# Second attention: the sums of the probabilities behind the third round of values, and straight programs on all engines

**Profiler page.** One profiled execution on the slowest core, in us unless ns is written; L12 is line 12 of the kernel. 1 busy time (PEld: TensorE's weight loads), 2 busy tenths in 40 slices (PEclk: granted clock), 3 DMA queues, 4 the chain that ended last, 5 costly groups with the idle time before them and its releaser, 6 DMA issues. The chain is left out here.

```text
span 2267.9 us, 54293 instructions
## 1 busy us (share of the span) xinstructions
PE 1900.0 (84%) x18758; PEld 830.3 (37%) x18758; DVE 1651.5 (73%) x2981; ACT 1222.3 (54%) x2345; POOL 1145.3 (51%) x686
## 2 busy tenths in 40 slices
PE   6467653999999956948997999999999999999975
PEld 3257531222222234633442333333333333333324
DVE  8932565787777655444656888988889888898857
ACT  5321151777777710215662666666666666666655
POOL 8532540000000036331000888888888888888877
PEclk9778776799999966978997999999999999999995
DMA  1210055111111041136886222222222222222201
GB/s 45 48 28 2 0 157 147 35 41 36 34 42 34 19 144 51 52 100 203 284 285 187 61 73 77 76 71 64 74 76 76 72 65 73 76 76 74 64 6 42
DMA packets 239495, 179.62 MB, mean 79 GB/s; under 512 B 59764, under 2 KB 226804, under 8 KB 239108
## 3 DMA queue, kind: packets, MB, share of 16 engines
q1 hardware_dynamic: 230916, 170.02, 26.7%
q0 software_dynamic: 2944, 7.10, 1.1%
q10 hardware_dynamic: 5504, 0.73, 0.2%
HBM read 101.16 MB, written 75.26 MB: 78 GB/s over the span
## 5 line engine op out<-in xcount | busy, mean ns | idle before, releaser
L964 ACT ACTIVATE probs_l<-exp_l 128x512 f32<-128x512 f32 x1024 | 580.2, 600 | 324.0 <-PE exp_l L1013 311.8
L924 DVE TENSOR_REDUCE maxima_l<-max_l 128x1 f32<-128x512 f32 x1024 | 673.8, 685 | 102.1 <-PE max_l L1000 91.3
L901 POOL TENSOR_TENSOR part_sums_l<-probs_l 128x1024 f32<-128x1024 f32 x256 | 622.9, 2433 | 196.9 <-ACT probs_l L964 185.9
L1000 PE MATMUL max_l<-k_stack_l,q_stack_l 96*128 96x512 f16 x1024 | 402.4, 393 | 28.4 <-DVE pv_bank_l L916 10.4
L1013 PE MATMUL exp_l<-q_stack_l,k_stack_l 100*128 100x512 f16 x1024 | 389.5, 382 | 0.1
L1215 DVE TENSOR_REDUCE maxima_l<-max_l 128x2 f32<-128x1024 f32 x256 | 305.6, 1222 | 81.0 <-PE max_l L1298 80.1
L1251 ACT ACTIVATE probs_l<-exp_l 128x512 f32<-128x512 f32 x512 | 282.8, 598 | 118.5 <-PE exp_l L1312 117.3
L1048 PE MATMUL pv_bank_l<-probs_l,v_ring_l 128*32 128x512 f32 x2048 | 273.0, 605 | 0.3 <-issue 0.3
L1000 PEld LDWEIGHTS max_l<-k_stack_l,q_stack_l 96*128 96x128 f16 x1024 | 99.2, 97 | 414.9 <-DVE maxima_l L924 382.6
L1724 POOL IOTA rows_e<- 128x32 int32 x1 | 0.2, 183 | 456.6 <-POOLq L26 456.6
L907 POOL TENSOR_TENSOR part_sums_l<-part_sums_l 128x512 f32<-128x512 f32 x128 | 183.5, 1434 | 10.0
(11 more groups left out here) (277 smaller groups left out, 2573.2 us busy)
## 6 DMA issues: line engine op xcount, KB each, us to landing
scratch_qk_l<-parts_g SPq DMA_DIRECT2D x128, 256.0 KB, 2.2
q_stack_l<-scratch_qk_l SPq DMA_DIRECT2D x192, 128.0 KB, 2.7
k_stack_l<-scratch_qk_l SPq DMA_DIRECT2D x192, 128.0 KB, 2.8
scratch_v_l<-v_g SPq DMA_DIRECT2D x32, 512.0 KB, 3.6
v_ring_l<-scratch_v_l SPq DMA_DIRECT2D x64, 256.0 KB, 2.9
scratch_stack_l<-parts_c SPq DMA_DIRECT2D x96, 128.0 KB, 2.4
q_stack_l<-scratch_stack_l SPq DMA_DIRECT2D x64, 96.0 KB, 2.1
k_stack_l<-scratch_stack_l SPq DMA_DIRECT2D x64, 96.0 KB, 2.1
```

The costliest lines, as they stand in the source:

```text
L901: pool.tensor_tensor(part_sums[:, i, h, :, :], probs[:, i, h, 0:2, :], probs[:, i, h, 2:4, :], ALU.add).then_inc(pair_sum.sem, 1)
L924: dve.reduce_max(maxima[:, s % 2, at % NT, at // NT:at // NT + 1], max_ps[at % 2][:, :], AX).then_inc(max_taken.sem, 1)
L964: act.activation(probs[:, i, at // NT, at % NT, :], exp_ps[exp_bank(s, at)][:, :], ACT.Exp, scale=a.scale).then_inc(prob_tile.sem, 1)
L1000: pe.matmul(max_ps[at % 2][:, :], qs[0:SHIFT_ROW, s % RING, h, k * P:(k + 1) * P], ks[0:SHIFT_ROW, s % RING, h, :], start=True, stop=True) ...
```

**Old kernel.**

- time, median of 3 runs: 2272.72 us (2269.35 to 2279.47)
- profiled execution's own time: 2269.61 us
- span of the profile: 2267.9 us
- mean granted clock of TensorE: 0.895
- busy share of the span, PE / DVE / ACT / POOL: 84% / 73% / 54% / 51%
- the same from 1400 to 2000 us, three stretches of 200 us, PE busy: 197.54, 197.10, 197.25 us
- DVE busy in these: 177.37, 178.59, 177.77 us
- granted clock in these: 1.00, 1.00, 1.00

**Task.**

```python
qkv = (x @ w_qkv).reshape(b, n, 3, 32, 32)
qkv = jnp.transpose(qkv, (2, 0, 3, 1, 4))
q, k, v = qkv[0], qkv[1], qkv[2]
dots = jnp.einsum('bhnd,bhmd->bhnm', q, k) * 32 ** -0.5
attn = jax.nn.softmax(dots, axis=-1)
out = jnp.einsum('bhnm,bhmd->bhnd', attn, v)
out = jnp.transpose(out, (0, 2, 1, 3)).reshape(b, n, 32 * 32)
out = out @ w_out + b_out
...
```

**Patch.** Three things in the second attention. On TensorE the round of sums moves from place 7 to place 9, directly behind the third round of values; the transposes of the sums move from 10 to 12 (directly behind the fourth round), those of the inverses from 14 to 15, the second half of the output projection from 15 to 14. ScalarE's copy of the sums moves from place 8 to 10, and VectorE's reciprocal and copy from 11 to 13. The hardware loops of SyncE, GpSimd, VectorE and ScalarE become written-out programs, with waits for constants in place of waits for register values.

```diff
-        def stream(eng, step):
-            for s in range(U):
-                step(0, s)
-            with eng.Fori(1, B) as turn:
-                for s in range(U):
-                    step(turn, s)
-            for s in range(OUT_LAG):
-                step(B, s)
...
-            for s in range(U):
-                step(0, s)
-            with sp.Fori(1, B - 1) as turn:
-                for s in range(U):
-                    step(turn, s)
-            for s in range(U):
-                step(B - 1, s, s + 1 < U)
-            step(B, 0, False)
+            for n in range(M + 1):
+                step(n // U, n % U)
...
-            stream(pool, step)
+            for n in range(M + OUT_LAG):
+                step(n // U, n % U)
...
-                    if at == 11 and exists(turn, s, PV_LAG):
+                    if at == 13 and exists(turn, s, PV_LAG):
 
                         dve.wait_ge(sumsT_ps.sem, sumsT_ps.made(n - PV_LAG, 0))
...
-            stream(dve, step)
+            for n in range(M + OUT_LAG):
+                step(n // U, n % U)
...
-                    if at == 8 and exists(turn, s, PV_LAG):
+                    if at == 10 and exists(turn, s, PV_LAG):
 
                         act.wait_ge(sums_ps.sem, sums_ps.made(n - PV_LAG, 0))
...
-            stream(act, step)
+            for n in range(M + OUT_LAG):
+                step(n // U, n % U)
...
-                    if at in (4, 15) and exists(turn, s, OUT_LAG):
+                    if at in (4, 14) and exists(turn, s, OUT_LAG):
...
-                        if at == 15:
+                        if at == 14:
                             ins.then_inc(y_ps.sem, 1)
...
-                    if at == 7:
+                    if at == 9:
 
                         pe.wait_ge(key_sum.sem, key_sum.made(m, HG // 2 - 1))
...
-                    if at == 10:
+                    if at == 12:
 
                         pe.wait_ge(sums_sb.sem, sums_sb.made(m, 0))
...
-                    if at == 14:
+                    if at == 15:
 
                         pe.wait_ge(inv_rows_ready.sem, inv_rows_ready.made(m, 0))
```

More of the change, by code:

```diff
@@ L829, in exists @@
         def exists(turn, s, lag):
-            return not isinstance(turn, int) or 0 <= turn * U + s - lag < M
-        def stream(eng, step):
-            for s in range(U):
-                step(0, s)
-            with eng.Fori(1, B) as turn:
-                for s in range(U):
-                    step(turn, s)
-            for s in range(OUT_LAG):
-                step(B, s)
+            return 0 <= turn * U + s - lag < M
         def nth(turn, s, unit):
@@ L861, in load, with step @@
                 if exists(turn, s, RING):
-                    wait_ge(sp, score_tile.sem, score_tile.made(turn * U + s - RING, TILES - 1), g.passed)
+                    sp.wait_ge(score_tile.sem, score_tile.made(turn * U + s - RING, TILES - 1))
                 load_group(sp, g, a, scratch, turn * U + s, slot)
-            def step(turn, s, more=True):
-                first = isinstance(turn, int) and turn * U + s == 0
-                if more and not first:
+            def step(turn, s):
+                first = turn * U + s == 0
+                if exists(turn, s + 1, 0) and not first:
                     load(turn, s + 1)
@@ L871, in step @@
                     if exists(turn, s, RING):
-                        wait_ge(sp, pv_ps.sem, pv_ps.made(turn * U + s - RING, 0), g.passed)
+                        sp.wait_ge(pv_ps.sem, pv_ps.made(turn * U + s - RING, 0))
                     load_values(sp, g, scratch, turn * U + s, s % RING)
                 if exists(turn, s, 1):
-                    wait_ge(sp, shift_ready.sem, shift_ready.made(turn * U + s - 1, 0), g.passed)
+                    sp.wait_ge(shift_ready.sem, shift_ready.made(turn * U + s - 1, 0))
                     for k in range(NT):
@@ L946, in step @@
                         dve.wait_ge(y_ps.sem, y_ps.made(n - OUT_LAG, 0))
-                        tiles = bass.ds((turn - 1) * NT, NT)
+                        tiles = slice((turn - 1) * NT, turn * NT)
                         dve.tensor_tensor(out[:, tiles, :], y_bank[:, :].rearrange("p (k d) -> p k d", k=NT), addend(tiles),
                                           ALU.add).then_inc(y_taken.sem, 1)
-            stream(dve, step)
+            for n in range(M + OUT_LAG):
+                step(n // U, n % U)
         @block.scalar
```

**Estimate beforehand.** TensorE looked like the bound in the second attention, with VectorE as hidden partner. Waits of 0.75 + 0.3 less 0.24 saved made 0.8 us a group, 51 us in 64 groups: 2322 us, range 2270 to 2346 us.

**Outcome.** The edit cost 3.4% of the run time.

The changed kernel took 2349.54 us (2348.38 to 2357.29) against 2271.92 us for the kernel before: a ratio of 1.0345, 95% interval 1.0326 to 1.0365, so 3.4% slower, about 78 us. The prediction named the right direction, but 2322 us, and its range ended at 2346 us.

A forecast was written before the change was run, and what follows sets the result against it.

The forecast's parts named there:

- the hidden partner: Second attention: TensorE looks like the bound at 14.87 us a group, but max products wait for VectorE's reductions through two banks.
- The merged rounds: Sums right behind the third round of values on TensorE: sparing one entry and drain saves about 0.24 us a group.
- The max products of tiles 8 and 9: Without the sums at place 7, max 8 waits some 0.55 us for VectorE and max 9 about 0.2 us more.
- The later part: After the double round VectorE runs dry, then catches up with the reciprocals behind tile 13: an estimated 0.3 us a group.
- The written-out programs: Straight programs in place of hardware loops: worth nothing, since queued reductions already follow without gaps.
- The sum: Net loss in the second attention: 0.75 + 0.3 - 0.24 = 0.8 us a group, 51 us in 64 groups.
- The strongest way to the other side: VectorE's 1.28 us addition falls to about 0.7, VectorE keeps up, the merge's 15 us remain: 2258 us; faster given 0.14.

**Why the prediction named the right direction and too small a loss.**

The change made the kernel 78 us slower (2349.54 against 2271.92 us), where 51 were forecast. The main cause of the measured outcome: the new places make TensorE and VectorE wait for each other in turn, 1.25 us a group more than before. The max products use two banks, so TensorE can be at most two tiles ahead of VectorE's reductions, which follow one another every 0.60 us or so, while TensorE can deliver a tile every 0.44 us. The work that TensorE does between the tiles (rounds of values, sums, transposes) is where VectorE catches up. The change gathers this work in two lumps, behind tile 9 and behind tile 12, leaves bare runs of tiles ahead of and between them, and puts VectorE's reciprocal and copy behind the second lump. In the bare runs TensorE waits for VectorE, in the lumps VectorE runs dry (gaps of 1.68 and 1.31 us in a group, where the longest before was 0.69). Shown by taking VectorE's limits away: with its reductions over half of each tile and GpSimd's additions cut to 64 of 512 columns, the new places took 2216.51 us against 2220.54 with the old ones, which the scatter of the runs does not tell apart; with the full work they took 2349.54 against 2271.92.

- **TensorE looks like the bound, VectorE is the hidden partner.** Right. TensorE was busy for 197 of 200 us before, and yet no work was added to it: its busy time fell to 189 of 200 us.
- **The merged rounds (the sums directly behind the third round of values) spare 0.24 us a group.** Right: 2.17 us were measured from the exp product ahead of them to the next max product, 0.23 us less than two lone rounds would take; the forecast gave no working for the size. The Trainium skill, in "TensorEngine Tiling (Array Packing)", section "Tiling Modes", says that a change of tiling mode drains the engine. The trace agrees: a lone round on 32-column strips holds the next max product back by 1.00 us, while a second round behind it starts after 0.89 us.
- **The max products of tiles 8 and 9 (max 8 and 9 for short) wait 0.55 and 0.2 us, as the sums no longer cover VectorE's late addition.** Right: 0.64 and 0.16 us, 0.80 in place of 0.75.
- **The later part, with the reciprocals behind tile 13, costs an estimated 0.3 us.** This is the step that failed: the later part costs about 0.7 us. In the group read from the trace max 12 is 0.29 us late, the fourth round and its transposes take 0.05 longer than they would apart, and max 0 and 1 of the next step are 0.34 and 0.07 late, together 0.75. The moves of the transposes, the reciprocal and copy and the projection alone, with the sums left at place 7, made the kernel 44.5 us slower, 0.69 us a group. The estimate counted one wait where there are two: the catching up with the reciprocals was put at 0.3 and is the 0.41 of max 0 and 1; the wait of max 12 was put at nothing. The transposes of the sums had stood between tiles 10 and 11 and had given VectorE 0.44 us just when it had to catch up; without them max 12 must wait. The reciprocal and the copy had filled VectorE's time while TensorE did the fourth round; now VectorE is idle there, does them afterwards, and max 0 and 1 wait. This split is read from the timelines; no run moved the transposes or the reciprocals by themselves.
- **The written-out programs are worth nothing.** Right: with the programs written out and nothing moved the kernel took 2269.36 us against 2270.15.
- **The sum.** 0.80 + 0.75 - 0.23 = 1.32 us for the group shown, 1.25 us on average over 63 groups, where 0.8 was forecast: 79 us in place of 51. The 0.45 us of the later part that were missing in the group shown are 29 us in 64 groups, about the whole of the 27.5 us between the forecast of 2322 us and 2349.54.
- **The strongest way to the other side, the addition falling to 0.7 us in the new phase.** It did not come: the addition took 1.35 us after 1.28, since it still begins inside an addition of GpSimd's of 2.36 us (1.56 us after its start, 1.63 before the change) and ends 0.55 us behind it. The same addition takes 0.68 us where it meets none. By an estimate from these numbers the 0.67 us of holding are as long as the whole 0.64 us wait of max 8; no run cut GpSimd's additions alone, so how the loss divides between VectorE's reductions and GpSimd's hold is not shown.

**What to carry to other kernels.**

Where two engines hand tiles over through two banks, the work between the tiles is also the slack in which the slower one catches up; before gathering it, write down tile by tile when each reduction ends and when the bank is wanted, all the way round the loop. A saving of 0.23 us a group on the engine that looks full stood against 1.55 us of tiles that waited or came late. Count a moved piece of work twice: what waits where it now stands, and what goes idle where it used to stand.

**What the runs showed that was not expected.**

Making VectorE faster made its addition slower. With reductions over half a tile, VectorE came to its addition of two partial sums 0.76 us after GpSimd had begun an addition of 2.36 us, and it took 2.14 us, against 1.35 with the full reductions and 0.68 where it meets no work of GpSimd's, ending 0.54 us after GpSimd's; the copy of the inverses took 1.30 us instead of 0.43 to 0.48. With GpSimd's additions cut to 64 columns, both were back at 0.68 and 0.43 us. The Trainium skill, in "SBUF — State Buffer", section "SBUF: two separate sides", says that VectorE and GpSimd share a pair of ports, which one of them holds for a whole instruction while the other is blocked, among other cases when VectorE's instruction has two SBUF inputs and GpSimd's reads SBUF. The trace agrees, by 0.68 against 2.14 us for the same addition. So a first test of the main cause, which shortened the reductions alone, still left the new places 40 us behind the old ones (2300.91 against 2260.7 us); only with GpSimd's hold gone as well did the loss disappear.
